# The first product with the values ahead of a row-maxima chunk, and the gated selection behind the statistics of the first norm

## The chip, the cores and the metric

The kernel runs on one core of one Trainium2 chip. The time is device microseconds of one execution; the figure that is compared is the median over several executions. Before the change it is 442.57 us, the median of 3 (442.54 to 442.94). The profile shows one execution of its own.

## What is computed

A transformer layer on 16 sequences of 256 tokens of width 128, 16 heads of width 8. Cut to what matters:

```python
q, k, v = x @ wq + bq, x @ wk + bk, x @ wv + bv        # per head; q and k are rotated
scores = q @ k.T / sqrt(8) + causal mask
out = softmax(scores) @ v
x = layernorm(x + out @ wo + bo)                        # the first norm
probs = softmax(x @ wg); idx = argmax(probs)            # 8 experts, one for each token
mask = one_hot(idx) * (place of the token in its expert's queue < 512)
y = sum_e gate * mask_e * (x @ W_e.T + b_e)
x = layernorm(x + y)                                    # the second norm
```

## The kernel before

The engines run a pipeline over the 16 sequences, written out by hand for each engine, with semaphores between them. A step `s` works on several sequences at once, one stage of each: `n = s+2` is loaded, projected and rotated; `a = s+1` and `b = s` get the maxima of their score rows; `c = s-1` gets its scores a second time, their exponentials and the product with the values; `d = s-2` gets the output projection, the first norm, the choice of the expert and the experts' products; `e = s-3` gets the gated selection, the second norm and is stored. Steps run from -2 to 17; those from 3 to 12 are a loop whose body holds two of them, the others are written out.

A step has 15 slots (`SLOTS`), and each engine's queue is written slot by slot; inside a slot the order of the code is the order of the queue. The scores of a sequence are cut into 11 chunks (`CHUNKS`). In a slot PE (TensorE) may hold: one chunk of scores for the exponentials (`ps_b`, L943, masks ahead of it at L926), one chunk of scores for the row maxima (`ps_a`, mask L926 and scores L954), and one chunk of the product with the values (`ps_pv`, L969). The table `MAXIMA_IN` gives the chunk of maxima of a slot: chunk 3 in slot 0, 4 in slot 2, 5 in slot 3, 6 in slot 4, 7 in slot 5, 8 in slot 6, 9 in slot 7, 10 in slot 8; chunks 0 to 2 are taken in the last three slots of the step ahead. The first product with the values (chunk 0) stands in slot 4 (`PV_SLOT`). Behind it in slot 4 stands the output projection of `d` (L990), which needs `attn` of VectorE.

A chunk of maxima lies in one of two PSUM banks in turn (four in step 0), so PE's wait for `a_taken` ahead of the mask asks that VectorE has reduced the chunk two before it. VectorE (DVE) reduces each chunk at L747 into `row_max`. Ahead of the product with the values PE waits for the exponential of the chunk (`exp_done`, ScalarE L555), and at chunk 0 also for the values placed on the diagonal (`v_done`, GpSimd L448) and for the last sequence's sums having left `ps_pv` (`pv_copied`).

On VectorE, slots 2 to 5 hold also `attn` (L766), the selection over the experts of the second token tile of `e` (`y_sel`, L722), the gated selection `add_experts` (L715: two operations that make `z2` from `y_sel`, the gate and `x1`, all in SBUF), then `z1` of `d` (L773: the output projection plus `x_bias`, which GpSimd makes at L426), its statistics (`norm_stats`, L702 and L706), and in slot 5 `x1` (L779), which waits for the inverse deviation that GpSimd makes in two operations (L386, L388, the latter a power of two columns). PE turns `x1` in slot 7 (L998). The tensor `x1` is one buffer: `add_experts` reads the `x1` of `e`, and slot 5 writes that of `d` over it. The second norm's statistics of `z2` stand in slot 11.

Of the kernel before, what the change touches and what calls it, by code (L numbers as in the profile page):

```python
# [34 lines left out]
NBLK = S // BLK  # L35
# [35 lines left out]
def width(j):  # L71
    return S - BLK * j
# [11 lines left out]
def parts_of(chunk):  # L84

    blocks, groups = chunk
    return [(j, g, group_columns(chunk) * i + sum(width(b) for b in blocks[:n]))
            for i, g in enumerate(groups) for n, j in enumerate(blocks)]


def layer_kernel(nc, x, wq, bq, wk, bk, wv, bv, wo, bo, wg, W, b, const, expert_rows, out):
# [8 lines left out]
    with ExitStack() as ctx:  # L100
# [115 lines left out]
        def after(eng, name, t, per=1, k=0):  # L216

            n = t * per + k
            if isinstance(n, int):
                n = min(n, B * per)  # L220
                if n <= 0:
                    return
            eng.wait_ge(s_[name], n)
# [46 lines left out]
        def is_step(s, which):  # L270

            return isinstance(s, int) and s == which

        def has(t):
            return not isinstance(t, int) or 0 <= t < B

        def maxima_bank(t, k):

            return (ps_a + ps_b)[k % 4] if is_step(t, 0) else ps_a[k % 2]

        def maxima_at(slot, a, b):

            if slot >= SLOTS - EARLY:
                return [(a, slot - (SLOTS - EARLY))] if has(a) else []
            return [(b, k) for k in MAXIMA_IN.get(slot, ())] if has(b) else []
# [322 lines left out]
        def _(dve):  # L608
# [89 lines left out]
            def norm_stats(z, st, mv, n, d):  # L698

                after(dve, f"z{n}_done", d, 1, 1)  # L700
                for t in range(2):
                    dve.bn_stats(st[:, t, :], z[:, t, :]).then_inc(s_[f"st{n}_done"], 1)  # L702
                for t in range(2):
                    after(dve, f"st{n}_done", d, 2, t + 1)
                    dve.nop(nofuse=True)
                    dve.bn_aggr(mv[:, t, :], st[:, t, :]).then_inc(s_[f"mv{n}_done"], 1)  # L706

            def add_experts(e, z2):

                if z2 is not z1:  # L710
                    after(dve, "out_done", e)
                for t in range(2):
                    after(dve, "moe_taken", e, 2, t + 1)
                    after(dve, "gk_done", e, 1, 1)
                    last = dve.scalar_tensor_tensor(out=z2[:, t, :], in0=y_sel[:, t, :], scalar=gate_of(e)[:, t:t + 1],  # L715
                                                    in1=x1_of(e)[:, t, :], op0=ALU.mult, op1=ALU.add)
                last.then_inc(s_["z2_done"], 1)
# [7 lines left out]
            def step(s, p, half):  # L725
                n, a, b, c, d, e = s + 2, s + 1, s, s - 1, s - 2, s - 3
                for slot in range(SLOTS):
# [34 lines left out]
                    if slot == 2 and has(d):  # L762
# [1 line left out]
                        after(dve, "y_ready", d)  # L764
                        after(dve, "den_done", d, 2, 2)
                        dve.tensor_tensor(attn[:, :], weighted[:, :], inv_den[:, :], ALU.mult).then_inc(s_["normed"], 1)  # L766
                    if slot == (11 if is_step(s, B + 1) else 4) and has(e):
                        add_experts(e, z2)
                    if slot == 4 and has(d):

                        after(dve, "y_ready", d, 1, 1)
                        after(dve, "xb_done", d, 1, 1)
                        dve.tensor_tensor(z1[:, :, :], ps_n[:, 0:2 * 128].rearrange("p (t f) -> p t f", t=2),  # L773
                                          x_bias[:, :, :], ALU.add).then_inc(s_["z1_done"], 1)
                        norm_stats(z1, st1, mv1, 1, d)
                    if slot == 5 and has(d):
                        after(dve, "rs1_done", d, 1, 1)
                        for t in range(2):
                            dve.tensor_scalar(x1_of(d)[:, t, :], z1[:, t, :], mv1[:, t, 0:1], rs1[:, t:t + 1],  # L779
                                              ALU.subtract, ALU.mult).then_inc(s_["x1_done"], 1)  # L780
# [76 lines left out]
        def _(pe):  # L857
# [70 lines left out]
            def step(s, p, half):  # L928
                n, a, b, c, d = s + 2, s + 1, s, s - 1, s - 2
                q = 1 - p  # L930
                for slot in range(SLOTS):
                    k = slot - B_SLOT
                    if has(c) and 0 <= k < NCH:
# [10 lines left out]
                                           q_plain[q][:, g, BLK * j:S], start=(k in CUT_LATE and i == 0), stop=True,  # L944
                                           skip_group_check=True)
                        mm.then_inc(s_["b_ready"], 1)
                    for t, k in maxima_at(slot, a, b):
                        at = p if t is b else q
                        if k == 0:
                            after(pe, f"aops_loaded{at}", half(0 if t is b else 1), OPS_LOADED, OPS_LOADED)  # L950
                        after(pe, "a_taken", t, NCH, max(k - (3 if is_step(t, 0) else 1), 0))
                        masks(maxima_bank(t, k), CHUNKS[k], mask_a_bf, True)
                        for j, g, col in parts_of(CHUNKS[k]):
                            mm = pe.matmul(maxima_bank(t, k)[:, col:col + width(j)], diag_block(q_diag[at], g, NBLK - 1 - j),  # L954
                                           k_plain[at][:, g, 0:width(j)], start=False, stop=True, skip_group_check=True)
                        mm.then_inc(s_["a_ready"], 1)
                    if slot == 12 and has(d) and not (is_step(s, B) or is_step(s, B + 1)):
                        experts(d, n, 0)
                    k = slot - PV_SLOT
                    if has(c) and 0 <= k < NCH:  # L960
                        if k in CUT_LATE:
                            after(pe, "cut_done", c, len(CUT_LATE), CUT_LATE.index(k) + 1)
                        else:
                            after(pe, "exp_done", c, NCH, k + 1)
                        if k == 0:
                            after(pe, "v_done", c, 1, 1)
                            after(pe, "pv_copied", c)
                        for j, g, col in parts_of(CHUNKS[k]):
                            mm = pe.matmul(ps_pv[:, g // 4, BLK * j:S], v_diag[q][:, j, 128 * g:128 * g + 128],  # L969
                                           probs[:, k % PR, col:col + width(j)], start=(j == 0 and g == 0),  # L970
                                           stop=(k == NCH - 1), skip_group_check=True)
                        mm.then_inc(s_["pv_ready"], 1)
                    if slot == 11 and has(b):
                        after(pe, "parted", b, 4, 4)
                        if has(d):
                            after(pe, "route_done", d, 1, 1)
                        for i in range(NBLK // 2):
                            mm = pe.matmul(ps_n[:, BLK * i:BLK * i + BLK],
                                           max_parts[:, 2 * i:2 * i + 2, :].rearrange("p i m -> p (i m)"), stacked_bf[:, :],
                                           start=(i == 0), stop=True, skip_group_check=True)  # L980
                        mm.then_inc(s_["ex_ready"], 1)
# [142 lines left out]
```

## Time and profile before

| | us |
|---|---|
| median of 3 runs | 442.57 |
| profiled execution | 441.9 |
| its span, first to last instruction | 440.2 |
| PE busy (TensorE, matmuls) | 390.1 |
| PEld busy (weight loads, beside PE) | 344.4 |
| DVE busy (VectorE) | 335.4 |
| POOL busy (GpSimd) | 208.9 |
| ACT busy (ScalarE) | 174.0 |

Busy times are sums over the span. The listing in order of time gives start, duration, engine, line, operation, tiles (out<-in), shape and count of merged instructions; in square brackets stands the idle time of the engine just before, with what ended it. Matmuls overlap in the array, so starts of neighbours lie closer than the durations say.

### The profile page before, as it was taken

Reading aid. Unit: us, or ns where it says so; the run is one execution under the profiler, and the core shown is the slowest. Engines: PE = TensorE matmul, PEld = TensorE weight load, DVE = VectorE, ACT = ScalarE, POOL = GpSimd, SP = SyncE. Lnnn points to the kernel's source line nnn. Section 1 sums busy time; section 2 is a strip of 40 time slices with the busy share of each in tenths; the row PEclk is TensorE's granted clock in tenths of the full one; section 3 lists DMA queues with packets and bytes.
Section 4 is the critical chain, followed back from the end, with each engine's and each line's share of the span. In section 5 each row is a group of like instructions: output and inputs, shape, how many; then the busy total and the mean of one; then the engine's idle time right before and its main releaser. Section 6 shows DMA issues by size and latency. Waiting matters only on the chain.

```text
span 440.2 us, 10525 instructions
## 1 busy us (share of the span) xinstructions
PE 390.1 (89%) x3222; PEld 344.4 (78%) x3222; DVE 335.4 (76%) x878; ACT 174.0 (40%) x377; POOL 208.9 (47%) x376
## 2 busy tenths in 40 slices
PE   4363997999999999999999999999999999999880
PEld 4353696979798888979797979888897979797750
DVE  5658656778887978888878888797888786866564
ACT  6551234343434334343434343443434343435300
POOL 6274134433646454554646364645456464243314
PEclk9998799999999999999999999999999999999986
DMA  5296773929477784939393968777493939701000
GB/s 148 72 193 151 121 101 79 168 69 144 95 132 117 127 117 118 127 101 150 88 164 83 139 96 141 101 134 112 117 127 95 149 93 157 102 5 30 1 13 25
DMA packets 145828, 47.33 MB, mean 108 GB/s; under 512 B 104349, under 2 KB 142113, under 8 KB 145802
## 3 DMA queue, kind: packets, MB, share of 16 engines
q1 hardware_dynamic: 139898, 42.68, 60.7%
q10 hardware_dynamic: 5184, 2.36, 2.7%
q0 software_dynamic: 720, 1.97, 1.6%
q8 instruction: 13, 0.21, 0.2%
q14 instruction: 13, 0.11, 0.1%
HBM read 30.73 MB, written 14.68 MB: 103 GB/s over the span
## 4 chain that ended last, share of the span: by engine, by line
PE 79%; DVE 8%; issue 5%; DMA 2%; SPq 1%; ACT 1%; ACTq 1%; POOL 1%; DVEq 0%; POOLq 0%
PE ps_pv L969 35%; PE ps_ab L954 7%; PE ps_ab L943 6%; PE ps_m L887 6%; PE ps_m L888 6%; PE ps_m L889 5%; PE ps_ab L926 5%; PE ps_m L900 3%; DVE row_max L747 3%; PE ps_n L990 2%; DMA q_diag<-plain_parts 1%; PE ps_n L1040 1%; DVE inv_den L761 1%; ACTq L590 1%; PE ps_n L1058 1%
## 5 line engine op out<-in xcount | busy, mean ns | idle before, releaser
L969 PE MATMUL ps_pv<-probs,v_diag 128*128 128x192 f32 (+3 forms) x1024 | 186.2, 318 | 1.3 <-ACT probs L555 1.2
L555 ACT ACTIVATE probs<-ps_ab 128x512 f32<-128x512 f32 (+1 forms) x176 | 98.2, 559 | 160.3 <-PE ps_ab L943 154.7
L969 PEld LDWEIGHTS ps_pv<-probs,v_diag 128*128 128x128 f32 x1024 | 145.8, 191 | 6.9 <-ACT probs L555 2.1
L747 DVE TENSOR_REDUCE row_max<-ps_ab 128x2 f32<-128x512 f32 (+3 forms) x176 | 110.5, 632 | 16.2 <-PE ps_ab L954 14.9
L954 PE MATMUL ps_ab<-k_plain,q_diag 128*128 128x192 bf16 (+3 forms) x512 | 66.8, 241 | 0.0
L943 PE MATMUL ps_ab<-q_plain,k_diag 128*128 128x192 bf16 (+3 forms) x512 | 64.8, 234 | 0.0
L926 PE MATMUL ps_ab<-mask_a_bf,ident_bf 128*128 128x128 bf16 (+2 forms) x176 | 45.1, 256 | 19.5 <-DVE row_max L747 11.0
L448 POOL COPY v_diag<-v_rows 64x128 f32<-64x128 f32 x64 | 24.6, 384 | 65.9 <-ACT v_rows L577 63.9
L722 DVE TENSOR_REDUCE y_sel<-ps_m 128x128 f32<-128x1024 f32 x30 | 36.6, 1220 | 10.1 <-PE ps_m L900 10.1
L926 PEld LDWEIGHTS ps_ab<-mask_a_bf,ident_bf 128*128 128x128 bf16 x176 | 17.7, 101 | 31.9 <-DVE row_max L747 18.4
L954 PEld LDWEIGHTS ps_ab<-k_plain,q_diag 128*128 128x128 bf16 x512 | 37.4, 102 | 5.5 <-issue 0.6
L943 PEld LDWEIGHTS ps_ab<-q_plain,k_diag 128*128 128x128 bf16 x512 | 35.6, 99 | 3.7
L386 POOL TENSOR_SCALAR rs<-mv 128x2 f32<-128x2 f32 x32 | 7.4, 231 | 55.8 <-DVE mv L706 55.7
L480 POOL TENSOR_TENSOR rot_rest<-rot 128x512 f32<-128x512 f32 x15 | 17.6, 1171 | 33.3 <-ACT rot L601 33.3
L926 PE MATMUL ps_ab<-mask_b_bf,ident_bf 128*128 128x128 bf16 x128 | 28.6, 224 | 0.4 <-ACT probs L555 0.4
L887 PE MATMUL ps_m<-we_hi,x1t_hi 128*128 128x512 f32 x60 | 27.6, 460 | 0.4 <-DVE y_sel L722 0.4
L759 DVE RECIPROCAL inv_den<-sums 128x128 f32<-128x128 f32 x16 | 15.2, 953 | 16.3 <-ACT sums L519 16.3
L397 POOL TENSOR_SCALAR y_out<-z,mv,rs 128x128 f32<-128x128 f32 x30 | 24.0, 803 | 3.4 <-POOL rs L388 3.4
L477 POOL TENSOR_TENSOR rot<-rot_cs 128x512 f32<-128x512 f32 x15 | 19.3, 1287 | 11.4 <-DVE rot_cs L819 9.6
L733 DVE TENSOR_TENSOR probs<-probs,cst 128x256 f32<-128x256 f32 (+1 forms) x48 | 24.4, 509 | 0.0
L388 POOL TENSOR_TENSOR rs<-rs,minus_half 128x2 f32<-128x2 f32 x32 | 23.0, 720 | 2.7
L888 PE MATMUL ps_m<-we_lo,x1t_hi 128*128 128x512 f32 x60 | 24.2, 403 | 0.0
(162 smaller groups left out, 730.4 us busy)
## 6 DMA issues: line engine op xcount, KB each, us to landing
plain_parts<-rot SPq DMA_DIRECT2D x180, 64.0 KB, 2.0
k_plain<-plain_parts SPq DMA_DIRECT2D x16, 384.0 KB, 3.9
q_diag<-plain_parts SPq DMA_DIRECT2D x32, 192.0 KB, 5.3
q_plain<-plain_parts SPq DMA_DIRECT2D x16, 384.0 KB, 6.2
k_diag<-plain_parts SPq DMA_DIRECT2D x32, 192.0 KB, 6.7
x_in<-in_L_attn_x_dram SPq DMA_DIRECT2D x16, 128.0 KB, 5.8
x_res<-in_L_attn_x_dram SPq DMA_DIRECT2D x16, 128.0 KB, 3.1
out_dram<-y_out POOLq DMA_DIRECT2D x15, 128.0 KB, 2.6
```

The lines of the kernel that those rows point to most:

```text
L397: last = pool.tensor_scalar(y_out[:, t, :], z2[:, t, :], mv2[:, t, 0:1], rs2[:, t:t + 1], ALU.subtract, ALU.mult)
L448: last = pool.tensor_copy(dst[:, :, :, HD * hl:HD * hl + HD], src[:, :, :, HD * hl:HD * hl + HD])
L555: act.activation(probs[:, k % PR, 0:cols], ps_b[k % 2][:, 0:cols], ACT.Exp, scale=SCALE)\
L722: dve.tensor_reduce(y_sel[:, t, :], expert_bank(d, t)[:, :, :].rearrange("p a (e f) -> p f (a e)", e=4), AX.X, ALU.max).then_inc(s_["moe_t ...
L733: dve.tensor_tensor(diagonal, diagonal, C("keep_b").unsqueeze(1).broadcast_to([128, len(CHUNKS[k][1]), BLK]), ALU.min).then_inc(s_["cut_do ...
L747: last = dve.tensor_reduce(row_max[:, NBLK - 1 - j, groups[0]:groups[-1] + 1], scores[:, :, col:col + width(j)], AX.X, ALU.max)
L887: pe.matmul(out, sh, mh, start=start, stop=False, skip_group_check=True)
L888: pe.matmul(out, sh, ml, start=False, stop=False, skip_group_check=True)
L926: return pe.matmul(v, ident_bf[:, :], rows, start=True, stop=False, skip_group_check=True)
L943: mm = pe.matmul(ps_b[k % 2][:, col:col + width(j)], diag_block(k_diag[q], g, j), q_plain[q][:, g, BLK * j:S], start=(k in CUT_LATE and i ...
L954: mm = pe.matmul(maxima_bank(t, k)[:, col:col + width(j)], diag_block(q_diag[at], g, NBLK - 1 - j), k_plain[at][:, g, 0:width(j)], start=F ...
L969: mm = pe.matmul(ps_pv[:, g // 4, BLK * j:S], v_diag[q][:, j, 128 * g:128 * g + 128], probs[:, k % PR, col:col + width(j)], start=(j == 0 ...
```

## The change

Two things are moved. On PE, in slot 4 alone, the mask and the scores of the row-maxima chunk come behind the product with the values instead of ahead of it; for this the code of the maxima becomes the function `row_maxima`. On VectorE, `add_experts` goes from the place ahead of `z1` in slot 4 to slot 5, behind the maxima of that slot and ahead of `x1`; there a wait is added, so that `x1` is written only when the selection has read the old one. In the last step (`B + 1`) `add_experts` stays in slot 11.

```diff
-                    if slot == (11 if is_step(s, B + 1) else 4) and has(e):
-                        add_experts(e, z2)
                     if slot == 4 and has(d):
...
                         norm_stats(z1, st1, mv1, 1, d)
+                    if slot == (11 if is_step(s, B + 1) else 5) and has(e):
+                        add_experts(e, z2)
                     if slot == 5 and has(d):
                         after(dve, "rs1_done", d, 1, 1)
+                        if not is_step(s, B + 1):
+                            after(dve, "z2_done", e, 1, 1)
...
+                def row_maxima(slot):
+
+                    for t, k in maxima_at(slot, a, b):
+                        at = p if t is b else q
+                        if k == 0:
+                            after(pe, f"aops_loaded{at}", half(0 if t is b else 1), OPS_LOADED, OPS_LOADED)
+                        after(pe, "a_taken", t, NCH, max(k - (3 if is_step(t, 0) else 1), 0))
+                        masks(maxima_bank(t, k), CHUNKS[k], mask_a_bf, True)
+                        for j, g, col in parts_of(CHUNKS[k]):
+                            mm = pe.matmul(maxima_bank(t, k)[:, col:col + width(j)], diag_block(q_diag[at], g, NBLK - 1 - j),
+                                           k_plain[at][:, g, 0:width(j)], start=False, stop=True, skip_group_check=True)
+                        mm.then_inc(s_["a_ready"], 1)
...
-                    for t, k in maxima_at(slot, a, b):
...
+                    if slot != PV_SLOT:
+                        row_maxima(slot)
...
                         mm.then_inc(s_["pv_ready"], 1)
+                    if slot == PV_SLOT:
+                        row_maxima(slot)
```

## Rows read from the trace of the kernel before

**Rows 1.** The page: busy us, share of the span, instructions of an engine

```profile
PE 390.1 (89%) x3222; PEld 344.4 (78%) x3222; DVE 335.4 (76%) x878; ACT 174.0 (40%) x377; POOL 208.9 (47%) x376
```

**Rows 2.** The table by stretches: a steady step's length

```profile
core 0: us, PE busy (x) PEld busy (x) DVE busy (x) ACT busy (x) POOL busy (x), PEclk, DMA share, GB/s
...
240.00:264.00 24.00, 23.38 (x202) 20.91 (x201) 20.01 (x54) 9.77 (x22) 12.54 (x24) 1.00 0.80 119
```

**Rows 3.** The waits: engine, line, releaser: us in total, times, longest

```profile
DVE x L779 <- POOL rs L388: 11.1, 15, 1.2
...
PE ps_ab L926 <- DVE row_max L747: 11.0, 16, 1.2
```

**Rows 4.** The listing in order of time: PE, slots 4 to 6 of a step

```profile
238.21 0.38 PE L943 MATMUL ps_ab<-q_plain,k_diag 128*128 128x256 bf16 x2
239.22 0.39 PE L926 MATMUL ps_ab<-mask_a_bf,ident_bf 128*128 128x512 bf16 x1 [0.62 <-DVE row_max L747]
...
239.68 1.11 PE L969 MATMUL ps_pv<-probs,v_diag 128*128 128x256 f32 x4
240.62 0.61 PE L990 MATMUL ps_n<-wo_in,attn 128*128 128x128 f32 x4
...
241.12 0.38 PE L943 MATMUL ps_ab<-q_plain,k_diag 128*128 128x256 bf16 x2
241.34 0.22 PE L926 MATMUL ps_ab<-mask_a_bf,ident_bf 128*128 128x128 bf16 x1
...
242.68 0.22 PE L926 MATMUL ps_ab<-mask_a_bf,ident_bf 128*128 128x128 bf16 x1
```

**Rows 5.** The same listing: first and last of the 14 holes

```profile
71.72 0.39 PE L926 MATMUL ps_ab<-mask_a_bf,ident_bf 128*128 128x512 bf16 x1 [0.62 <-DVE row_max L747]
...
380.82 0.39 PE L926 MATMUL ps_ab<-mask_a_bf,ident_bf 128*128 128x512 bf16 x1 [0.62 <-DVE row_max L747]
```

**Rows 6.** The same listing: DVE in the same step

```profile
238.53 0.63 DVE L747 TENSOR_REDUCE row_max<-ps_ab 128x4 f32<-128x512 f32 x1
...
241.14 0.68 DVE L747 TENSOR_REDUCE row_max<-ps_ab 128x8 f32<-128x512 f32 x1
241.74 0.60 DVE L715 SCALAR_TENSOR_TENSOR z<-y_sel,gate_kept,x 128x128 f32<-128x128 f32 x2
242.26 0.42 DVE L773 TENSOR_TENSOR z<-ps_n,x_bias 128x256 f32<-128x256 f32 x1
...
243.54 0.56 DVE L747 TENSOR_REDUCE row_max<-ps_ab 128x2 f32<-128x384 f32 x1
244.72 0.61 DVE L779 TENSOR_SCALAR x<-z,mv,rs 128x128 f32<-128x128 f32 x2 [0.62 <-POOL rs L388]
```

**Rows 7.** The same listing: ACT, the first three exponentials of the step

```profile
237.42 1.89 ACT L555 ACTIVATE probs<-ps_ab 128x512 f32<-128x512 f32 x3 [0.92 <-PE ps_ab L943]
```

**Rows 8.** The same listing: POOL, x_bias and the power of the first norm

```profile
240.77 0.74 POOL L426 TENSOR_TENSOR x_bias<-x_res,out_bias 128x256 f32<-128x256 f32 x1
...
243.97 0.72 POOL L388 TENSOR_TENSOR rs<-rs,minus_half 128x2 f32<-128x2 f32 x1
```

**Rows 9.** The same listing: PE's weight loads, the turning of x1

```profile
245.78 0.36 PEld L998 LDWEIGHTS ps_n<-cst,x 128*128 128x128 f32 x2
```

**Rows 10.** Two lines of DVE: duration ns min/median/max, first and last start

```profile
L805 DVE TENSOR_TENSOR chosen<-rank,first x16: 174/290/305, 82.6 to 425.6; 128x16 bf16<-128x16 f32 x16
...
L766 DVE TENSOR_TENSOR attn<-weighted,inv_den x16: 407/409/737, 71.6 to 417.2; 128x256 f32<-128x256 f32 x16
```

**Rows 11.** The listing in order of time: POOL and DVE where both read SBUF

```profile
250.08 0.29 POOL L453 TENSOR_TENSOR max_wide<-row_max,cst 128x64 f32<-128x64 f32 x1 [0.24 <-POOL v_diag L448]
...
250.10 0.30 DVE L805 TENSOR_TENSOR chosen<-rank,first 128x16 bf16<-128x16 f32 x1
...
416.86 0.82 POOL L402 DMA_DIRECT2D out_dram<-y_out  x1 [0.56 <-POOL y_out L397]
```

More of the change, by code:

```diff
@@ L946, in step @@
                         mm.then_inc(s_["b_ready"], 1)
-                    for t, k in maxima_at(slot, a, b):
[L948 to L956, printed above, removed]
+                    if slot != PV_SLOT:
+                        row_maxima(slot)
                     if slot == 12 and has(d) and not (is_step(s, B) or is_step(s, B + 1)):
```

## The prediction

> **What bounds the kernel now.** I read the views in this order. First the table of engines: PE is busy for 89% of the span, DVE for 76% [rows 1]. A share over the whole span mixes filling, steady steps and tail, so next the table by stretches: in a steady step of about 23.9 us PE is busy 23.38 of 24.00 us at a granted clock of 1.00, every other engine has room [rows 2]. What is missing is 0.62 us, and it is one hole. The table of waits names it: PE waits for DVE's row maxima 16 times, 11.0 us in all [rows 3]. The listing of PE in order of time shows where: always ahead of the mask of row-maxima chunk 6, in slot 4 [rows 4]. It comes back in 14 steps (s = 2 to 15), 0.62 us each time, from 71.72 to 380.82 us [rows 5]; the two other waits of the 16 belong to the first steps and have nothing to do with slot 4.
>
> **Why PE waits there.** Chunks of maxima alternate between two PSUM banks, so chunk 6 needs the bank of chunk 4, which DVE must have reduced. DVE does that from 238.53 for 0.63 us, to 239.16; PE's mask starts at 239.22 [rows 4, 6]. A release thus costs 0.05 to 0.06 us. Behind the waiting mask in PE's queue stand the rest of chunk 6 and the first product with the values (ps_pv, chunk 0), which does not need that bank at all.
>
> **Part 1, on PE: product ahead of chunk 6.** Nothing is added or removed: 4 matmuls of the product go ahead of 1 mask and 8 score matmuls; no DMA is issued by either. What the product waits for is early: the exponential of chunk 0 is the first of three that start at 237.42 and take 1.89 together, 0.63 each, so it ends at 238.05 [rows 7]. The others (values placed by POOL, sums copied by ACT) come from before the step's slot 0.
>
> How much of the hole goes? The 0.62 is counted from the modelled end of the last matmul. In the pipeline the next chunk starts 0.22 us after a pair like the one at 238.21, as the pair at 241.12 and its follower at 241.34 show. At 238.21 the follower came at 239.22, 1.01 us later. So 1.01 - 0.22 = 0.79 us of PE's time is lost in a step [rows 4], and I take this, not 0.62. In the new order the product starts at 238.43, lasts as long as now (239.68 to 240.62, 0.94), and chunk 6 starts at 239.37, when its bank has been free since 239.22. Chunk 6 takes 0.46 (239.22 to 239.68) as now: PE reaches the output projection at 239.83 instead of 240.62 [rows 4]. Chunk 6 is done at the same time as now, so nobody on DVE loses by it.
>
> What is late next? Chunk 8 in slot 6, at 242.68 now, 241.89 then, needs the maxima of chunk 6: 241.14 + 0.68 + 0.05 = 241.87 [rows 4, 6]. DVE is busy without a break ahead of that, so this row doesn't move. The margin is 0.02 us: PE gets the 0.79, and hardly more could be had. I allow 0.03 us a step for this, 0.4 us in all. The price if the row_max came later is one for one.
>
> **Part 2, on DVE: the gated selection behind the statistics.** Two operations (0.60 us as a pair, 0.52 to the next start, at 241.74) leave the place ahead of z1 and go behind z1, two statistics, two aggregates and the maxima of chunk 7 [rows 6]. They issue no DMA, and their reader (statistics of the second norm, slot 11) comes some ten us later. z1 can then start at 241.74 instead of 242.26: the projection is ready (PE, part 1) and x_bias from POOL is done at 241.51 [rows 6, 8]. So POOL's power for the first norm runs from 243.45 to 244.17 instead of 243.97 to 244.69 [rows 8], and x1 can start at 244.20 instead of 244.72 [rows 6]. Today DVE idles 0.62 us there for POOL, 11.1 us over 15 times [rows 3, 6]; the pair now fills that: chunk 7's maxima from 243.02, the pair from about 243.49 to 244.09. The added wait (x1 must not be overwritten before the selection has read it) is for DVE's own pair: 244.09 + 0.06 = 244.15, still ahead of POOL's 244.17. Queued behind this wait are x1, the maxima of chunk 8, the first cut of the diagonal and the rest of DVE's slots 6 and 7; PE waits for x1 in slot 7.
>
> Does part 2 earn time of its own? Only by keeping DVE out of PE's way. x1 ends 0.61 after its start: 244.81, released 244.87; PE's weight load for the transpose of x1 is at 245.78 now [rows 9], at 244.99 then. With x1 where it is now (245.33 + 0.06 = 245.39) PE would stand 0.40 us. So part 1 alone would be worth about 0.4 a step, and part 2 guards the other 0.4. I count it at nothing beyond that.
>
> **The unknown cost.** In its new place the pair, whose two inputs both lie in SBUF, runs beside POOL's two-column power; no row of this trace shows these two together. The nearest rows: DVE's 16-column comparison with two SBUF inputs takes 174 ns at the least and 290 ns in the median, beside a POOL operation that began just ahead of it, 0.12 more; the 256-column one took 737 ns instead of 409 once, at 417.24 beside POOL's store, 0.33 more [rows 10, 11]. Bounds: nothing (the power reads two columns only and is done reading early; a gain isn't possible from contention), and at most the whole of the power, the pair starting at 244.17. The nearest in size of POOL's reading is the 0.12: x1 then starts at 244.09 + 0.12 + 0.06 = 244.27, ends 244.88, is released at 244.94, still ahead of 244.99. I take no cost, and keep the other end as a rival.
>
> **The sum.** 14 steps x 0.79 = 11.1; less 0.4 for the thin margin, less 0.2 for the last two steps, where PE skips work ahead of slot 7 (no new sequence) and x1 is needed earlier: 10.5. Filling, tail and steps without maxima are untouched. The profiled execution took 441.9 us (span 440.2, 1.7 around it), 0.67 under the median of 442.57; taken off the profiled one it gives 431.4, off the median 432.1. I forecast the median: 432.1.
>
> **Rivals.**
> A. DVE and POOL shut each other out. If the pair waits for the whole power, it runs 244.17 to 244.77, x1 starts at 244.82, is released at 245.48, and PE stands 0.49 us ahead of the transpose. That leaves 0.79 - 0.49 = 0.30 in the 13 steps with a selection (s = 3 to 15) and 0.79 in one: 4.7 us, 437.9. For it: the stretched rows [rows 10, 11]; against: the stretch there was never a whole POOL operation. The Trainium skill, "SBUF — State Buffer", section "Who interferes with whom", has a rule that speaks for this rival and so against part 2: a DVE instruction with two SBUF inputs and a GpSimd instruction that reads SBUF take one shared port for the whole instruction, the later one blocks fully. By that rule the result is rival A's; the stretched rows agree in kind, but the 0.12 beside a POOL operation of its size is less than the whole.
> B. The period is held elsewhere and the hole moves. A loop through DVE or the loads of the next sequence would then take over and the time stays near 442.5. Against: DVE is busy 20.01 of 24.00 us [rows 2] and PE shows no other steady wait.
> C. Slower. The product now stands at the head of PE's queue, with chunk 6 ready behind it. If the exponential of chunk 0 came late, PE would idle. Break-even is a release at 239.22; ACT ends it at 238.05, 1.1 us earlier, with ACT idle before it [rows 7]. Were it two exponentials (1.26) later, it would be released at 239.36, 0.14 past break-even, x 14 = 2.0 us: 444.5. I see nothing that delays it.
>
> **How the numbers follow.** Forecast (430.8 to 433.5): 0.66. A and what lies between (433.5 to 438): 0.20. B: 0.08, half of it inside 0.2% and half with some gain. C: 0.06. The range 430.8 to 438.0 takes in the forecast and A, 0.86; its lower end is the full 11.1 and the profiled run's offset (442.57 - 11.1 - 0.67). A change under 0.2% (0.9 us) can't be told from none in this kernel. Faster: 0.66 + 0.20 + 0.04 = 0.90; same 0.05 (0.04 of B, 0.01 of C); slower 0.05.
>
> **What would show it.** Right: the 14 holes ahead of chunk 6 are gone, the product starts about 0.22 after the pair ahead of it, steps last 23.1 us, DVE's idle time ahead of x1 shrinks from 0.62 to near nothing. Wrong in part 1: a PE wait for ACT ahead of the product, or for row_max ahead of chunk 8. Wrong in part 2: the pair or POOL's power longer than 0.60 and 0.72, and a PE wait for x1 in slot 7. Wrong in all: no holes, and still 23.9 us a step.

## The result, and the profile after

| | before | after |
|---|---|---|
| median, us | 442.56 (4 runs) | 432.49 (4 runs) |
| profiled execution, us | 441.9 | 433.4 |
| its span, us | 440.2 | 431.7 |

The changed kernel takes 0.9774 of the time before, with a 95% interval of 0.9754 to 0.9793: 10.1 us less by the medians. Timed once more beside the kernel before, it took 430.70 against 441.67, 0.976 (0.9715 to 0.9806).

Lines have moved by up to 15: masks L926 is now L928, scores for maxima L954 is L942, scores for the exponentials L943 is L958, the product L969 is L976, the output projection L990 is L999, the turning of `x1` L998 is L1007, `z1` L773 is L771, `x1` L779 is L781.

The page's busy line, against [rows 1]: the engines work about as long as before, in a shorter span.

```profile
PE 388.5 (90%) x3222; PEld 344.2 (80%) x3222; DVE 332.3 (77%) x878; ACT 173.8 (40%) x377; POOL 210.9 (49%) x376
```

The table by stretches, one steady step, against [rows 2]. The columns are busy us of each engine with its instructions, the granted clock, the DMA share and GB/s. PE is busy for all of the step's 23.10 us.

```profile
core 0: us, PE busy (x) PEld busy (x) DVE busy (x) ACT busy (x) POOL busy (x), PEclk, DMA share, GB/s
...
223.10:246.20 23.10, 23.10 (x203) 20.84 (x201) 19.61 (x53) 9.78 (x23) 12.77 (x24) 1.00 0.80 125
```

The waits, against [rows 3]: us in total, times, longest. PE's wait for the row maxima has fallen from 16 times to the 2 of the first steps. DVE's wait for POOL ahead of `x1` has shrunk from 11.1 to 6.1 us, but still comes 15 times.

```profile
DVE x L781 <- POOL rs L388: 6.1, 15, 0.8
...
PE ps_ab L928 <- DVE row_max L747: 2.2, 2, 1.2
...
PEld ps_n L1007 <- DVE x L781: 0.7, 3, 0.3
```

The listing in order of time, one step: PE's slots 4 to 6, then DVE, POOL and the weight load in the same step, against [rows 4], [rows 6], [rows 8] and [rows 9].

```profile
234.09 0.38 PE L958 MATMUL ps_ab<-q_plain,k_diag 128*128 128x256 bf16 x2
234.31 1.03 PE L976 MATMUL ps_pv<-probs,v_diag 128*128 128x256 f32 x4
235.18 0.38 PE L928 MATMUL ps_ab<-mask_a_bf,ident_bf 128*128 128x512 bf16 x1
...
235.63 0.69 PE L999 MATMUL ps_n<-wo_in,attn 128*128 128x128 f32 x4
236.15 0.22 PE L928 MATMUL ps_ab<-mask_b_bf,ident_bf 128*128 128x128 bf16 x1
...
237.54 0.39 PE L958 MATMUL ps_ab<-q_plain,k_diag 128*128 128x128 bf16 x4
237.76 0.22 PE L928 MATMUL ps_ab<-mask_a_bf,ident_bf 128*128 128x128 bf16 x1
...
237.02 0.68 DVE L747 TENSOR_REDUCE row_max<-ps_ab 128x8 f32<-128x512 f32 x1
237.62 0.41 DVE L771 TENSOR_TENSOR z<-ps_n,x_bias 128x256 f32<-128x256 f32 x1
...
239.24 0.60 DVE L715 SCALAR_TENSOR_TENSOR z<-y_sel,gate_kept,x 128x128 f32<-128x128 f32 x2
240.20 0.60 DVE L781 TENSOR_SCALAR x<-z,mv,rs 128x128 f32<-128x128 f32 x2 [0.35 <-POOL rs L388]
...
239.32 0.84 POOL L388 TENSOR_TENSOR rs<-rs,minus_half 128x2 f32<-128x2 f32 x1
...
240.86 0.36 PEld L1007 LDWEIGHTS ps_n<-cst,x 128*128 128x128 f32 x2
```

What to see there. The product starts 0.22 us behind the pair ahead of it (234.09 to 234.31). Product, chunk 6 and projection take 0.87 + 0.45 + 0.52 = 1.84 us from start to start; before they took 0.46 + 0.94 + 0.45 = 1.85 (from 239.22 [rows 4] to the next slot's mask at 241.07), with the hole of 0.79 on top. Chunk 8 starts at 237.76, exactly when PE is ready for it (237.54 + 0.22) and 0.06 behind the end of the maxima of chunk 6 (237.02 + 0.68). `x1` ends at 240.80 and its weight load starts at 240.86 without a wait. What is not as forecast is POOL's power: 0.84 us instead of 0.72, and the pair on DVE starts 0.08 ahead of it, where the forecast had it 0.04 behind.

Over the whole run: from the start of one output projection to that of the next is a step. There are 15 such gaps, and their median is 23.88 us before and 23.09 after. From the first projection to the last, 344.91 us became 334.70, 10.21 less. The first of the gaps varies from run to run (24.24 before; 23.09 here, 23.58 in the second profile of the changed kernel). The profiled execution as a whole gained only 8.5 us of span, since it lost 0.65 ahead of the first projection (73.13 before, 73.78 after) and 1.06 behind the last (22.16 before, 23.22 after). In the second profile of the changed kernel these two are 71.25 and 22.18, so the loss does not come with the change. What makes it is not shown. In the first 49 us the granted clock was 0.91 in the profile of before and 0.73 in this one of after, but it was 0.72 in the second, which reached its first projection soonest.

### The profile page after: what moved, and what is told of

Same layout as the page of the kernel before. It is cut to its first block, busy times and chain, and to the rows that moved or that the text cites. A ratio compares the mean times of both kernels' runs of the same rounds, so it can differ in the third digit from the quotient of the medians.

```text
span 431.7 us, 10539 instructions
## 1 busy us (share of the span) xinstructions
PE 388.5 (90%) x3222; PEld 344.2 (80%) x3222; DVE 332.3 (77%) x878; ACT 173.8 (40%) x377; POOL 210.9 (49%) x376
## 4 chain that ended last, share of the span: by engine, by line
PE 85%; DMA 4%; DVE 4%; POOL 2%; SPq 1%; issue 1%; ACT 1%; ACTq 1%; DVEq 0%; POOLq 0%
PE ps_pv L976 36%; PE ps_ab L958 8%; PE ps_ab L942 8%; PE ps_ab L928 6%; PE ps_m L890 5%; PE ps_m L891 5%; PE ps_m L889 5%; PE ps_m L902 3%; PE ps_n L999 2%; DMA q_plain<-max_rows 2%; DMA q_diag<-plain_parts 1%; PE ps_n L1049 1%; PE ps_n L1067 1%; PE ps_n L1007 1%; PE ps_m L1024 1%
## 5 line engine op out<-in xcount | busy, mean ns | idle before, releaser
L976 PE MATMUL ps_pv<-probs,v_diag 128*128 128x192 f32 (+3 forms) x1024 | 185.9, 317 | 1.2 <-ACT probs L555 1.2
L976 PEld LDWEIGHTS ps_pv<-probs,v_diag 128*128 128x128 f32 x1024 | 146.3, 192 | 7.0 <-ACT probs L555 1.5
L942 PE MATMUL ps_ab<-k_plain,q_diag 128*128 128x192 bf16 (+3 forms) x512 | 66.5, 241 | 0.0
L958 PE MATMUL ps_ab<-q_plain,k_diag 128*128 128x192 bf16 (+3 forms) x512 | 64.8, 234 | 0.0
L928 PE MATMUL ps_ab<-mask_a_bf,ident_bf 128*128 128x128 bf16 (+2 forms) x176 | 44.9, 255 | 10.9 <-DMA q_diag<-plain_parts 8.8
L942 PEld LDWEIGHTS ps_ab<-k_plain,q_diag 128*128 128x128 bf16 x512 | 37.2, 102 | 5.7 <-issue 0.8
L958 PEld LDWEIGHTS ps_ab<-q_plain,k_diag 128*128 128x128 bf16 x512 | 35.6, 98 | 3.6
L928 PEld LDWEIGHTS ps_ab<-mask_a_bf,ident_bf 128*128 128x128 bf16 x176 | 17.6, 100 | 21.6 <-DVE row_max L747 7.7
L928 PE MATMUL ps_ab<-mask_b_bf,ident_bf 128*128 128x128 bf16 x128 | 28.6, 223 | 1.2 <-DMA q_plain<-max_rows 0.8
L388 POOL TENSOR_TENSOR rs<-rs,minus_half 128x2 f32<-128x2 f32 x32 | 24.5, 765 | 2.7
L733 DVE TENSOR_TENSOR probs<-probs,cst 128x256 f32<-128x256 f32 (+1 forms) x48 | 24.2, 506 | 0.0
L889 PE MATMUL ps_m<-xt_hi,w_hi 128*128 128x256 f32 x64 | 20.5, 320 | 3.9 <-DVE xt_lo L737 3.9
```

The lines of the kernel that those rows point to most:

```text
L388: pool.tensor_tensor(rs[:, :], rs[:, :], minus_half[:, :], ALU.pow).then_inc(s_[f"rs{n}_done"], 1)
L733: dve.tensor_tensor(diagonal, diagonal, C("keep_b").unsqueeze(1).broadcast_to([128, len(CHUNKS[k][1]), BLK]), ALU.min).then_inc(s_["cut_do ...
L889: pe.matmul(out, sh, mh, start=start, stop=False, skip_group_check=True)
L928: return pe.matmul(v, ident_bf[:, :], rows, start=True, stop=False, skip_group_check=True)
L958: mm = pe.matmul(ps_b[k % 2][:, col:col + width(j)], diag_block(k_diag[q], g, j), q_plain[q][:, g, BLK * j:S], start=(k in CUT_LATE and i ...
```

## The experiments

Every kernel below is the changed one with the edit shown. "Step" is the median gap between output projections in its profile; the kernel before has 23.88, the changed one 23.09. Each ratio is against the kernel before on the same chip, with its 95% interval where there were enough runs.

| run | us | before | ratio | step |
|---|---|---|---|---|
| e1_product_only | 436.71 | 441.43 | 0.9885 (0.9853 to 0.9917) | 23.47 |
| e2_selection_only | 441.49 | 441.43 | 1.0002 (0.9978 to 1.0025) | 23.88 |
| e3_selection_slot10 | 431.88 | 441.43 | 0.9772 (0.9747 to 0.9797) | 23.11 |
| e5_late_exponential | 446.83 | 441.43 | 1.0103 (1.0072 to 1.0135) | 24.11 |
| after_again | 430.70 | 441.67 | 0.9760 (0.9715 to 0.9806) | 23.09 |
| e4_power_first | 430.89 | 441.67 | 0.9753 (0.9701 to 0.9804) | 23.10 |
| e6_late_maxima | 432.28 | 441.67 | 0.9774 (0.9723 to 0.9826) | 23.18 |
| e7_no_mask_chunk6 | 430.83 | 441.67 | 0.9754 (0.9711 to 0.9798) | 23.09 |
| e10_less_mask_and_room | 430.82 | 441.35 | 0.9739 (0.9698 to 0.9780) | 22.95 |
| e8_power_first_256 | 433.12 (one run) | 441.35 | | 23.23 |
| e9_power_first_512 | 438.11 (one run) | 441.35 | | 23.50 |
| e11_psum_filler | 433.77 (one run) | 442.64 | | 23.09 |

### Each part alone

The product moved, the selection left where it was:

```diff
+                    if slot == (11 if is_step(s, B + 1) else 4) and has(e):
+                        add_experts(e, z2)
                     if slot == 4 and has(d):
...
-                    if slot == (11 if is_step(s, B + 1) else 5) and has(e):
-                        add_experts(e, z2)
...
-                        if not is_step(s, B + 1):
-                            after(dve, "z2_done", e, 1, 1)
```

> The product with the values ahead of the row-maxima chunk in slot 4, the gated selection left in its old place ahead of z1. Theory: the hole of 0.79 us ahead of chunk 6 goes, but x1 then comes as late as in the kernel before (released 0.40 us after PE's weight load for its turning), so PE stands about 0.4 us ahead of the turning in the 13 steps that have a selection and keeps about 0.39 of the 0.79: about 437 us, and a PE wait for x1 in slot 7. Rival: VectorE's order doesn't matter, the whole gain is the product's: about 432.5 us and no such wait.

Measured: 4.7 us less than before, a step of 23.47. Its waits:

```profile
DVE x L779 <- POOL rs L388: 11.1, 15, 1.2
...
PEld ps_n L1005 <- DVE x L779: 5.1, 13, 0.5
```

DVE waits for POOL ahead of `x1` as long as before, and now the weight load of the turning waits for `x1`, 13 times and 0.39 each. Lined up instruction by instruction with the changed kernel, PE falls behind at three places. It is 0.07 us late at the mask of slot 7, which waits for DVE's maxima of chunk 7; 0.18 at the turning and 0.24 at the scores behind it; and 0.38 once the product of slot 8 runs, from where on it stays late by about that. This product needs the first cut of the diagonal (L733), which stands behind `x1` in DVE's queue. Its weight load starts 0.06 behind the end of the cut; in the changed kernel's step above the cut ends at 241.59 and the load starts at 241.67, so there is little room there either:

```profile
242.16 0.41 DVE L733 TENSOR_TENSOR probs<-probs,cst 128x256 f32<-128x256 f32 x1
...
242.63 0.97 PEld L974 LDWEIGHTS ps_pv<-probs,v_diag 128*128 128x128 f32 x8
```

So half of what the product's new place brings is lost again where `x1`, and what is queued behind it on DVE, is late. The size is that of part 2 of the prediction (0.40 late, "about 0.4 a step"). The way is not quite: PE's matmuls lose 0.18 by the turning, and the cut, to which the prediction gave no price, brings the loss to 0.38.

The selection moved, the product left where it was:

```diff
-                    if slot != PV_SLOT:
-                        row_maxima(slot)
+                    row_maxima(slot)
...
-                    if slot == PV_SLOT:
-                        row_maxima(slot)
```

> The gated selection behind the statistics of the first norm, PE's order as in the kernel before. Theory: PE still waits 0.62 us ahead of chunk 6 in 14 steps, since the maxima of chunk 4 don't move; x1 comes 0.4 to 0.5 us earlier and nobody waits for it: 442.5 us, no change. Rival: the earlier x1 shortens the step by itself: 436 to 439 us.

Measured: no change, to 0.25% on either side. The listing shows the hole in its old place, and an `x1` that comes earlier for nothing: DVE saves idle time ahead of `x1` (0.35 us instead of 0.62) and has it again two microseconds later, where it waits for ACT.

```profile
239.28 0.39 PE L928 MATMUL ps_ab<-mask_a_bf,ident_bf 128*128 128x512 bf16 x1 [0.62 <-DVE row_max L747]
...
244.37 0.60 DVE L781 TENSOR_SCALAR x<-z,mv,rs 128x128 f32<-128x128 f32 x2 [0.35 <-POOL rs L388]
...
246.88 0.42 DVE L787 TENSOR_TENSOR x1t_lo<-ps_n,x1t_hi 128x256 fp32r<-128x256 f32 x1 [0.64 <-ACT x1t_hi L559]
```

So the parts do not add up: 0.41 a step for the one, 0.00 for the other, 0.79 for both.

### The slower rival

The product was made to wait for three exponentials instead of one:

```diff
-                            after(pe, "exp_done", c, NCH, k + 1)
+                            after(pe, "exp_done", c, NCH, max(k + 1, 3))
```

> The changed kernel, but the product with the values at chunk 0 waits until the exponentials of chunks 0 to 2 are done, not chunk 0 alone. Theory (the slower rival of the prediction): the third exponential ends at 1.89 us after the first one's start, so the product begins 0.9 us later than now with chunk 6 ready behind it, 0.9 x 15 = 13 us: about 445.5, slower than before. Rival: what is lost ahead of the product is caught up later in the step, as PE has slack: 432.5 to 436.

Measured: 5.4 us slower than before. The waits, and PE in one step:

```profile
PE ps_pv L976 <- ACT probs L555: 13.0, 17, 1.2
```

```profile
240.78 0.38 PE L958 MATMUL ps_ab<-q_plain,k_diag 128*128 128x256 bf16 x2
241.93 1.13 PE L976 MATMUL ps_pv<-probs,v_diag 128*128 128x256 f32 x4 [0.77 <-ACT probs L555]
242.90 0.38 PE L928 MATMUL ps_ab<-mask_a_bf,ident_bf 128*128 128x512 bf16 x1
```

The product follows the pair ahead of it after 1.15 us, where the mask of before followed after 1.01 [rows 4]: 0.14 longer, which is the prediction's figure for rival C. But the step is 0.23 longer than before, since the product behind the hole takes 0.97 to its follower: 0.87 in the changed kernel, 0.94 in the kernel before [rows 4]. What goes with it is the product's first weight load: here it starts together with the matmul (both at 241.93), in the kernel before 0.03 ahead of it (239.65), in the changed kernel 0.10 ahead (234.21). 14 x 0.23 = 3.2; another 1.2 us lies in the last step but one (21.07 between projections, 19.88 before); the remaining 1.0 of the 5.4 is not traced. So the mechanism of rival C stands and its turning point fits, and its price was more than double the 2.0 that I gave it.

### How thin the margin at chunk 8 is

A clearing of 128x128 (0.17 us) ahead of the maxima of slot 4 on DVE:

```diff
                     for t, k in maxima_at(slot, a, b):
+                        if slot == 4:
+                            dve.memset(filler[:, :], 0.0)
```

> The changed kernel with the same small VectorE operation (about 0.15 us) ahead of the maxima of chunk 6 in slot 4. Theory: chunk 8 is released just in time (a margin of 0.02 us by the rows of before), so nearly the whole delay lands on PE in every step with maxima: 14 x 0.13 = 1.8 us, 434.3; x1, late by the same, adds nothing. Rival: PE has more room there: 432.5, no change.

Measured in one step:

```profile
236.89 0.17 DVE L742 MEMSET filler<- 128x128 f32 x1
236.97 0.62 DVE L750 TENSOR_REDUCE row_max<-ps_ab 128x8 f32<-128x512 f32 x1
...
237.36 0.39 PE L961 MATMUL ps_ab<-q_plain,k_diag 128*128 128x128 bf16 x4
237.66 0.23 PE L931 MATMUL ps_ab<-mask_a_bf,ident_bf 128*128 128x128 bf16 x1
```

Chunk 8 follows after 0.30 instead of 0.22, and the step grows by the same 0.08 at this place (by the medians 23.18 against 23.09). The maxima were put off by less than I had expected, as the reduction behind the clearing is shorter (0.62 against 0.68) and overlaps it. One for one, as forecast; in the time the 0.08 does not show (the intervals overlap).

The other direction: PE made faster by leaving the mask of chunk 6 out, so that the bank is opened by the first score matmul:

```diff
-                        masks(maxima_bank(t, k), CHUNKS[k], mask_a_bf, True)
-                        for j, g, col in parts_of(CHUNKS[k]):
+                        bare = slot == PV_SLOT
+                        if not bare:
+                            masks(maxima_bank(t, k), CHUNKS[k], mask_a_bf, True)
+                        for i, (j, g, col) in enumerate(parts_of(CHUNKS[k])):
...
-                                           k_plain[at][:, g, 0:width(j)], start=False, stop=True, skip_group_check=True)
+                                           k_plain[at][:, g, 0:width(j)], start=(bare and i == 0), stop=True,
+                                           skip_group_check=True)
```

> The changed kernel without the causal mask on row-maxima chunk 6 (left out: its one mask matmul of 512 columns in slot 4, 0.22 us of PE's time; the maxima of that chunk then run over masked columns too). Theory: PE comes to chunk 8 0.22 us sooner, but the maxima of chunk 6 on VectorE are held by VectorE's own queue and don't move, so PE waits there for what it saved: 432.5, less at most 0.3. Rival: PE alone sets the step now: 14 x 0.22 = 3.1 us faster, 429.4.

Measured: the same step, 23.09. What the mask saved is waited away at chunk 8, which follows after 0.40 instead of 0.22:

```profile
235.41 0.39 PE L961 MATMUL ps_ab<-q_plain,k_diag 128*128 128x128 bf16 x4
235.81 0.23 PE L928 MATMUL ps_ab<-mask_a_bf,ident_bf 128*128 128x128 bf16 x1
```

So in the changed kernel PE and DVE are level at chunk 8: whichever of them is made later there sets the step, and making PE alone faster brings nothing. To see whether DVE is the other half, the missing mask was joined with less work on DVE ahead of those maxima: the selection `select(e, 1)` from slot 3 to behind the maxima of slot 4, and `add_experts` in slot 10 as in the next experiment.

```diff
-                    if slot == (11 if is_step(s, B + 1) else 3) and has(e):
+                    if slot == (11 if is_step(s, B + 1) else 4) and has(e):
                         select(e, 1)
```

> Two buffers for x1 with the gated selection in slot 10, no causal mask on row-maxima chunk 6 (its one mask matmul is left out, so that the maxima of that chunk run over masked columns too), and VectorE's selection over the experts (1.2 us) behind the maxima of chunk 6 instead of ahead of them. Theory: without the mask alone PE waited for the maxima of chunk 6, because the 1.2 us operation stood ahead of them; with that out of the way PE keeps the 0.18 us a step: steps of 22.9 us, 14 x 0.18 = 2.5 us under the change, 0.971 of the kernel before. Rival: x1 is late next and takes it back: no change against the changed kernel.

Measured: chunk 8 no longer waits, and the step is 22.95, 0.14 less of the 0.18 expected:

```profile
237.93 0.39 PE L963 MATMUL ps_ab<-q_plain,k_diag 128*128 128x128 bf16 x4
238.15 0.22 PE L930 MATMUL ps_ab<-mask_a_bf,ident_bf 128*128 128x128 bf16 x1
```

The profile agrees with the reading; the time (0.9739 against 0.976, intervals overlapping) cannot tell it from the changed kernel.

### The pair beside POOL's power

Two copies of `x1` (`x1_two`, one for each parity of the step), so that the selection can stand in slot 10, far from the power:

```diff
-        z1, x1, z2 = sb("z1", [128, 2, 128]), sb("x1", [128, 2, 128]), sb("z2", [128, 2, 128])
+        z1, z2 = sb("z1", [128, 2, 128]), sb("z2", [128, 2, 128])
+        x1_two = [sb(f"x1_{p}", [128, 2, 128]) for p in range(2)]
...
-                    if slot == (11 if is_step(s, B + 1) else 5) and has(e):
-                        add_experts(e, z2)
...
+                    if slot == 10 and has(e) and not is_step(s, B + 1):
+                        add_experts(e, z2, 1 - p)
+                        after(dve, "z2_done", e, 1, 1)
```

> The changed kernel with two buffers for x1 and the gated selection in slot 10, where VectorE waits for PE and GpSimd doesn't run its power. Theory: GpSimd's power for the first norm goes back from 0.84 to 0.72 us, x1 comes 0.12 us sooner; since PE has work without a gap and reached x1 just in time, the steps stay at 23.1 us, only the step with the late x1 (23.4) is mended: 0 to 0.5 us faster than the change, 432.0 to 432.5. Rival: the shared reads cost each step, by 0.12 x 13 = 1.6 us: 430.9.

Measured: the power is back to 0.72 and the time is that of the changed kernel.

```profile
237.03 0.72 POOL L389 TENSOR_TENSOR rs<-rs,minus_half 128x2 f32<-128x2 f32 x1
...
237.79 0.60 DVE L778 TENSOR_SCALAR x<-z,mv,rs 128x128 f32<-128x128 f32 x2 [0.76 <-POOL rs L389]
```

So the pair is what stretches the power, and the 0.12 costs no time, since `x1` was in time with it. To see who gives way when the power comes first, a clearing was put ahead of the pair, of 128, 256 and 512 columns in e4, e8 and e9:

```diff
+        filler = sb("filler", [128, 128])
...
+                    if slot == 5 and has(e):
+                        dve.memset(filler[:, :], 0.0)
                     if slot == (11 if is_step(s, B + 1) else 5) and has(e):
                         add_experts(e, z2)
```

> The changed kernel with one small VectorE operation (clearing 128 x 128 of a spare tile, about 0.15 us) just ahead of the gated selection, so that GpSimd's power of two columns begins before the selection does, not 0.08 us behind it. Theory: the power reads its two columns early, the selection (0.34 us each operation, 0.60 the pair) is stretched by 0.1 us at most and the power is back at 0.72; x1 waits for the power as before the filler or up to 0.1 later: 432 to 433.5. Rival A of the prediction: the selection is blocked for the whole power, the pair takes 1.1 us and more, PE stands 0.4 to 0.5 us ahead of the turning of x1 in 13 steps: 437.5 to 438.5.

> The changed kernel with the clearing of a spare tile, now 128 x 256 (about 0.27 us), ahead of the gated selection, so that it begins about 0.2 us behind the start of GpSimd's power. Theory: the power needs the shared reads for a short part near its beginning; with the selection still ahead of that part it is stretched to 0.84 to 0.86, past it it is back at 0.72; the selection stays at 0.34 us an operation. Rival A: the power holds the reads to its end, and the selection's first operation is stretched by 0.3 to 0.5 us.

> The same with 128 x 512 (about 0.5 us): the selection begins 0.4 to 0.5 us behind the start of the power. Theory: power 0.72, selection 0.34 an operation; x1 comes behind the selection, 0.3 to 0.5 us later than in the change, and PE stands for it in slot 7: 434 to 437 us. Rival A: the selection's first operation stretched by 0.2 to 0.3 us, the rest the same.

Measured, the listing of the smallest and then of the largest:

```profile
236.79 0.17 DVE L776 MEMSET filler<- 128x128 f32 x1
236.87 0.48 DVE L716 SCALAR_TENSOR_TENSOR z<-y_sel,gate_kept,x 128x128 f32<-128x128 f32 x2
...
236.81 0.86 POOL L389 TENSOR_TENSOR rs<-rs,minus_half 128x2 f32<-128x2 f32 x1
```

```profile
240.76 0.48 DVE L776 MEMSET filler<- 128x512 f32 x1
241.16 0.49 DVE L716 SCALAR_TENSOR_TENSOR z<-y_sel,gate_kept,x 128x128 f32<-128x128 f32 x2
...
240.70 1.26 POOL L389 TENSOR_TENSOR rs<-rs,minus_half 128x2 f32<-128x2 f32 x1
```

I had not reckoned with the clearing making it worse, and so was wrong on the two larger sizes: the power took 0.86, 0.99 and 1.26 us. In the largest run the pair begins only 0.46 behind the power, and the clearing is all that DVE runs in between. Yet it is not the clearing by itself that holds POOL up. In the last two steps of the same run the clearing falls beside the first of POOL's two operations for the deviation, the one ahead of the power. With the pair behind the clearing this takes 0.60 us; in the last step, where no pair follows, it takes its usual 0.23 wholly inside the clearing:

```profile
398.87 0.48 DVE L776 MEMSET filler<- 128x512 f32 x1
398.98 0.60 POOL L387 TENSOR_SCALAR rs<-mv 128x2 f32<-128x2 f32 x1 [4.04 <-DVE mv L707]
...
415.40 0.48 DVE L776 MEMSET filler<- 128x512 f32 x1
415.51 0.23 POOL L387 TENSOR_SCALAR rs<-mv 128x2 f32<-128x2 f32 x1 [1.86 <-DVE mv L707]
```

So the pair queued behind a clearing holds POOL up before its own row starts. The pair is never longer than usual (0.48 and 0.49, against 0.60 behind a reduction). The two larger runs also show the price of a late `x1`, as in the first experiment. With 256 columns the matmuls of the turning still start on time, but the cut behind `x1` ends late, the product of slot 8 waits for it, and the step is 0.14 longer. With 512 the turning is late too; its waits:

```profile
PEld ps_n L1010 <- DVE x L784: 7.1, 14, 0.8
```

The wanted order, with no clearing ahead of the pair, came from another filler: a reduction of 192 columns of PSUM ahead of the maxima of slot 5.

```diff
+                        if slot == 5:
+                            dve.tensor_reduce(filler[:, :], scores[:, 0:1, 0:width(blocks[0])], AX.X, ALU.max)
```

> The changed kernel with a reduction of 192 columns out of PSUM (about 0.27 us, no SBUF input) ahead of the maxima of chunk 7, so that the gated selection begins about 0.19 us behind the start of GpSimd's power and nothing of VectorE reads SBUF ahead of it. In the three runs with a cleared tile the power ended 0.32 us behind the selection's end, whichever began first, but the clearing itself began ahead of the power. Theory: the power has a part of 0.4 us that needs no shared port, then waits for the selection, and ends 0.32 us behind it: about 1.05 us, the selection at 0.34 an operation. Rival: who begins first holds the port to its end: power 0.72, and the selection's first operation stretched to 0.7 us or more.

Measured:

```profile
238.50 0.55 DVE L750 TENSOR_REDUCE row_max<-ps_ab 128x2 f32<-128x384 f32 x1
238.96 0.60 DVE L716 SCALAR_TENSOR_TENSOR z<-y_sel,gate_kept,x 128x128 f32<-128x128 f32 x2
...
238.78 0.72 POOL L389 TENSOR_TENSOR rs<-rs,minus_half 128x2 f32<-128x2 f32 x1
```

My 1.05 for the power was wrong again, and so was a premise: only the smallest clearing began ahead of the power, by 0.02; the middle one began with it, the largest 0.06 behind it. Here the pair begins 0.18 behind the power, and both have the duration that they have alone, 0.60 and 0.72. DVE goes on to `x1` at 239.67, without a wait.

## Why the prediction was right, and where it was not

- **The bound.** Right: PE's hole ahead of chunk 6 was the period. All 14 are gone, and steps last 23.09 where 23.1 was forecast.
- **0.79 and not 0.62.** Right: a step is 0.79 shorter by the median. The 0.62 that the wait shows would have left 2.4 us of the gain unexplained (14 x 0.17).
- **Worth of the parts.** Right in size: product alone 0.41 a step (forecast about 0.4), selection alone nothing, the other 0.4 only with both. The way to it was half right. The prediction counted the 0.40 as a stand ahead of the turning; by there PE's matmuls have lost 0.18, and the rest goes where they wait for the cut of the diagonal. The sum is no luck, as the cut stands behind `x1` and is late by the same 0.4; but that it would be a wait was not seen.
- **Thin margin, 0.4 us in all.** The margin is as thin as forecast (the release and PE meet at 237.76), but its charge of 0.03 a step is not in the runs: a steady step gains the whole 0.79.
- **The last steps, 0.2 us.** About right: the step that took 22.22 us now takes 21.60, a gain of 0.62 instead of 0.79; the two behind it are unchanged (19.88 to 19.91, 15.94 to 15.86).
- **`x_bias` is done in time: failed in one step.** The prediction said that `z1` can start early as "x_bias from POOL is done at 241.51", read in one step [rows 8] and taken for all. In the step that the next listing shows, POOL issues its store late, `x_bias` comes 0.23 late for `z1`, everything behind follows, and the weight load of the turning waits for `x1`. That step's gap is 23.40. In the kernel before the same POOL row stood at 121.85, ended at 122.59 and was hidden by the pair that then ran ahead of `z1` on DVE (`z1` at 122.94). That one step thus costs 0.3 us, and it comes in both profiles of the changed kernel (23.40 and 23.42); it is by chance nearly what I had charged to the margin.

The changed kernel's listing in that step, POOL, DVE and the weight load:

```profile
120.46 0.95 POOL L402 DMA_DIRECT2D out_dram<-y_out  x1 [0.84 <-POOL y_out L397]
121.44 0.74 POOL L426 TENSOR_TENSOR x_bias<-x_res,out_bias 128x256 f32<-128x256 f32 x1
...
122.28 0.42 DVE L771 TENSOR_TENSOR z<-ps_n,x_bias 128x256 f32<-128x256 f32 x1 [0.23 <-POOL x_bias L426]
...
125.53 0.20 PEld L1007 LDWEIGHTS ps_n<-cst,x 128*128 128x128 f32 x2 [0.34 <-DVE x L781]
```

- **DVE's idle time ahead of `x1` "to near nothing": failed.** It is 0.35 us (6.1 in 15 times). The pair does fill its place, but it starts 0.12 earlier against the power than forecast, and the power that DVE waits for now takes 0.84.
- **The pair beside the power, taken at no cost.** Right in time, wrong in who pays and in the order. I bounded it by DVE being put off; the pair kept its 0.60 and POOL's power gave the 0.12. I had the pair 0.04 behind the power, and it starts 0.08 ahead: chunk 7's maxima, behind which it stands, start 0.43 or 0.56 ahead of the power in the kernel before, in turn in most steps, and I had read a step with 0.43 (243.54 to 243.97, [rows 6, 8]); in the changed kernel it is always about 0.56. That the size is the 0.12 of [rows 10, 11] is chance: where the pair starts 0.12 ahead, in the last three steps that show it, the power takes 0.80. The cost is hidden: without it (slot 10) the time is the same.
- **Rival A, the two shut each other out.** The Trainium skill, "SBUF — State Buffer", section "Who interferes with whom", names these two, a VectorE instruction with two SBUF inputs and a GpSimd one that reads SBUF, as ones that contend. The runs agree that they do, 0.84 against 0.72. That the later one is held for the whole of the other is not what they show: begun 0.18 us behind the power, the pair ran its usual 0.60. The price of a late `x1` is near what this rival had (a step of 23.50 with the largest clearing; 0.30 less than 23.9 in the rival), but it took a power of 1.26 us beside a clearing and the pair, not a pair held by the power.
- **The sum.** 10.5 forecast, 10.1 measured by the medians on the same chip (432.1 against 432.49). Between the first and the last projection, with 13 of the 14 holes, the sum's terms make 13 x 0.76 - 0.2 = 9.7; the two profiles show 10.21 and, with 335.27 us in the second, 9.64.

## What to carry to other kernels

Read a hole on a pipelined engine from start to start, against the same pair of instructions where nothing waits; the idle time counted from a modelled end is too small. Before counting a removed wait as won, carry the new times to every later wait of the same step, also to what is queued behind a late result: here half of the gain hung on a result of another engine that was 0.4 us late, and an edit that alone was worth nothing was worth that half. And read the row that feeds a moved instruction in every step, first and odd ones too, since what covered a late one may have moved away.

## What the runs showed of the hardware that was not expected

- POOL's two-column power (0.72 us) is stretched when the pair begins shortly ahead of it. It takes 0.84 with the pair begun 0.08 ahead, 0.80 with the pair 0.12 ahead, and ends 0.58 behind the end of the pair's first operation in both. It takes its 0.72 with the pair begun 0.25 ahead, whose first operation ends 0.09 into the power. And it keeps its 0.72 with the pair begun 0.18 behind it, and in one step of e6_late_maxima, where the pair begins 0.02 behind it:

```profile
99.87 0.73 POOL L389 TENSOR_TENSOR rs<-rs,minus_half 128x2 f32<-128x2 f32 x1
99.89 0.61 DVE L716 SCALAR_TENSOR_TENSOR z<-y_sel,gate_kept,x 128x128 f32<-128x128 f32 x2
```

  The pair keeps its time in every order. That each side needs the shared side only early, to read, would explain this; it is argued and was not tried by itself.
- With a clearing ahead of the pair the power takes 0.86, 0.99 and 1.26 us, though the pair's row starts 0.06, 0.19 and 0.46 behind the power; it again ends 0.57 to 0.58 behind the end of the pair's first operation. The clearing alone does not do this: without a pair behind it POOL's operation inside it took 0.23 as usual, and in e6_late_maxima POOL's `x_bias` took its usual 0.74 beside a clearing that a reduction follows.
- The pair took 0.48 us behind a clearing and 0.60 behind a reduction of PSUM, with the same tiles; its first operation took 0.23 instead of 0.34. That its inputs are already read while the clearing runs would fit this and the point above; it was not tried.
- The first f32 matmuls behind a hole are slower: the product took 0.97 to its follower with its first weight load starting together with the matmul, 0.94 with 0.03 of lead and 0.87 with 0.10. The lead was not varied by itself.
